# Graph network kernel: the edge network's first layer on the attributes, worked out in the second message passing in place of the attention

**Trace summary.** The page is one execution under the profiler, slowest core; times in us unless marked ns, Lnnn a source line. Parts: engine busy times, 40 slices in busy tenths (PEclk is TensorE's granted clock), DMA queues, the critical chain, the costliest instruction groups (busy, mean ns, idle before and its releaser), DMA issues. The chain is left out here.

```text
span 4564.1 us, 65938 instructions
## 1 busy us (share of the span) xinstructions
PE 4076.8 (89%) x16821; PEld 2284.3 (50%) x16821; DVE 3406.7 (75%) x9321; ACT 2709.6 (59%) x7220; POOL 2830.7 (62%) x2744
## 2 busy tenths in 40 slices
PE   7999969999999989699667988888989999999967
PEld 3456635555555545466454444444445555555543
DVE  8523349999999978577637888888888888888873
ACT  3222238888888831233446777777777777777720
POOL 3777767777777721033406777877778777777700
PEclk9999989999999999899888999999999999999988
DMA  5351138888888822467658999999999899898853
GB/s 185 117 185 54 47 131 259 254 253 253 255 258 255 249 95 63 163 200 227 224 205 253 225 228 220 223 223 224 221 228 221 212 218 223 216 215 211 182 176 131
DMA packets 368713, 910.66 MB, mean 200 GB/s; under 512 B 60879, under 2 KB 113086, under 8 KB 368089
## 3 DMA queue, kind: packets, MB, share of 16 engines
q0 software_dynamic: 209424, 663.87, 56.1%
q1 hardware_dynamic: 148287, 222.61, 14.8%
q10 hardware_dynamic: 10650, 20.19, 1.2%
HBM read 679.00 MB, written 227.92 MB: 199 GB/s over the span
## 5 line engine op out<-in xcount | busy, mean ns | idle before, releaser
L2197 POOL DMA_INDIRECT mid_acc<-m_out,m_il x416 | 693.7, 1668 | 143.8 <-issue 112.1
L2593 PE MATMUL m_pws<-m_w_s,m_hid 32*128 32x512 f32 x832 | 471.2, 647 | 146.7 <-DVE m_msg L2273 126.7
L2187 POOL DMA_INDIRECT m_drow<-mid_drow,m_ig x416 | 420.6, 1011 | 277.5 <-issue 113.3
L878 POOL DMA_INDIRECT s_kv<-mid_kv_rows,keep_slot x440 | 423.6, 963 | 189.0 <-PE s_pm L1105 125.8
L418 POOL DMA_INDIRECT mid_slots<-sort_rec,f_row x416 | 422.1, 1015 | 141.5 <-issue 96.3
L1105 PE MATMUL s_pm<-s_kv,keep_free 128*128 128x260 f32 x1760 | 466.3, 388 | 47.9 <-ACT s_kv L1022 38.9
L2601 PE MATMUL m_pm<-m_msg,m_same 128*128 128x512 f32 x832 | 487.1, 668 | 8.3 <-ACT m_out L2423 7.8
L2486 PEld LDWEIGHTS m_pip<-keep_ident,m_drow 128*128 128x128 f32 x2496 | 364.3, 202 | 242.8 <-issue 201.2
L2187 POOL DMA_INDIRECT m_srow<-mid_srow,m_ig x416 | 402.8, 968 | 126.9 <-issue 122.3
L2594 PE MATMUL m_pwf<-m_w_f,m_hid_f 32*128 32x512 f32 x832 | 476.6, 654 | 0.0
L1086 PE MATMUL s_pq<-queries_q,s_sameT 128*128 x880 | 464.7, 610 | 0.5 <-DVE s_kv L909 0.4
(11 more groups left out here) (399 smaller groups left out, 8613.5 us busy)
## 6 DMA issues: line engine op xcount, KB each, us to landing
mid_ys<-e_y SPq DMA_DIRECT2D x57, 256.0 KB, 3.5
e_line<-in_src_lines POOLq DMA_DIRECT2D x52, 256.0 KB
m_line<-in_src_lines SPq DMA_DIRECT2D x104, 128.0 KB, 6.0
m_xT<-mid_xhT SPq DMA_DIRECT2D x100, 128.0 KB, 6.1
g_a<-mid_acc SPq DMA_DIRECT2D x50, 256.0 KB, 3.5
keep_w<-in_w SPq DMA_DIRECT2D x16, 512.0 KB, 8.8
s_kv<-mid_kv_rows,keep_slot POOLq DMA_INDIRECT x440, 5.2
mid_slots<-sort_rec,f_row POOLq DMA_INDIRECT x416, 2.1
```

The lines of the kernel that those rows point to most:

```text
L878: pool.indirect_dma_start(kv[:, t % R, :], None, io["kv_rows"], bass.IndirectOffsetOnAxis(ap=keep.slot[:, t, 0:1], axis=0),).then_inc(s_g[ ...
L2187: pool.indirect_dma_start(row, None, table, bass.IndirectOffsetOnAxis(ap=ig[:, n, t:t + 1], axis=0),).then_inc(s_g[t % S], 16)
L2197: pool.indirect_dma_start(io["acc1"][k % NACC], bass.IndirectOffsetOnAxis(ap=il[:, t:t + 1], axis=0), out[:, k % R, :], None, compute_op=A ...
L2593: pe.matmul(pws[k % 2][:], hid[lanes, par, :], w_s2[lanes, :], start=True, stop=True)
```

**Timings so far.**

| | us |
|---|---|
| median of 3 runs | 4549.26 (4547.31 to 4566.43) |
| the profiled execution | 4566.09 |
| its span, from the first to the last instruction | 4564.1 |
| attention, by its stretch in the profile | 640 to 1626 |
| second message passing, by its stretch | 2386 to 4343 |

**Task.**

```python
# layer 0: attention over the edges of each receiver, 8 heads
att = jnp.einsum('mhd,mhd->mh', Q[receivers], K[senders]) / np.sqrt(DK)
msg = softmax_by_receiver(att)[..., None] * V[senders]
agg = segment_sum(msg, receivers)

# layer 1: message passing; ssp(x) = softplus(x) - log 2
w = ssp(edge_attr @ W_f1) @ W_f2 * (ssp(s0 @ W_s1) @ W_s2)
w1, w2, w3, w4 = jnp.split(w, 4, axis=-1)
out0 = w1 * x0e * sh0 + w4 * (einsum('eum,em->eu', x1e, sh1) / sqrt(3))
out1 = w2 * x0e * sh1 + w3 * x1e * sh0
out = segment_sum(merge(out0, out1), edge_dst)
```

**Patch.** The first layer on the attributes leaves the attention with all that belongs to it: the load, the four products, ScalarE's four steps, VectorE's step, the store and the waits on the shared bank. In the message passing `hid_f` is gone. Its place in SyncE's queue takes the load of the attributes. The bank `ph` has 256 columns for 128: `hidden` first multiplies a group's attributes into columns 128 to 255 (four products 32x32 with 128 columns) and then, behind the wait for `ipT`, makes the node part as before in columns 0 to 127. The three steps of `soften` and VectorE's `hidden` are unchanged in number and work on all 256 columns; L2594 takes its operand from `hid`. The buffer `away` is gone: the distances are written into `same`, where the comparison then works in place. So the first distance of a group waits for the sums of the tile before, and the comparison waits for nothing but the distances. Four loads of `w_f1` join the small weights.

```diff
@@ attend0
-                def attributes(i):
-                    need(sp, s_pf, i - 1)
-                    sp.dma_start(attr[:, i % 2, :], io["attr"][i]).then_inc(s_attr[i % 2], 16)
-
-                def hidden_out(i):
-                    sp.wait_ge(s_hid, i + 1)
-                    sp.dma_start(io["hid_f"][i], hid[:, i % 2, :]).then_inc(s_out[i % 2], 16)
...
-                    if (i := step(t, 8)) is not None:
-                        vec.wait_ge(s_soft, 3 * (i + 1))
-                        need(vec, s_out[i % 2], 16 * (i // 2))
-                        vec.scalar_tensor_tensor(hid[:, i % 2, :], pre[:], 0.0, soft, ALU.max, ALU.add).then_inc(s_hid, 1)
...
-                    for n in range(4):
-                        if (i := step(t, 3 + n)) is not None:
-                            soften(i, n)
...
-                    for k in range(4):
-                        rows = slice(HID * k, HID * (k + 1))
-                        ins = pe.matmul(pz[rows, :], w_f1[rows, :], attr[rows, i % 2, :], start=True, stop=True)
-                    ins.then_inc(s_pf, 1)
...
-                    need(pe, s_pre, layers)
@@ edges1
-        line, away = s.sb("line", [P, G, B, P], I16), s.sb("away", [P, 2, B, P])
+        line = s.sb("line", [P, G, B, P], I16)
...
-        soft, hid = s.sb("soft", [P, P]), s.sb("hid", [P, 2, P])
+        soft, hid = s.sb("soft", [P, 2 * P]), s.sb("hid", [P, 2, 2 * P])
...
-                    need(sp, s_wm, EU * (b - 1))
-                    sp.dma_start(hid_f[:, b % 2, :], io["hid_f"][b]).then_inc(s_hf[b % 2], 16)
+                def attributes(b):
+
+                    need(sp, s_h, EU // B * (b - 1))
+                    sp.dma_start(attr[:, b % 2, :], io["attr"][b]).then_inc(s_attr[b % 2], 16)
...
+                    act.dma_start(w_f1[HID * n:HID * (n + 1), :], io["w_f1"][:, :]).then_inc(s_w, 16)
...
-                        need(act, s_same, q - 1)
-                    ins = act.activation(away[:, q % 2, a, :], line[:, q % G, a, :], ACT.Abs, bias=keep.src[:, B * q + a:B * q + a + 1],
+                        need(act, s_seg, B * (q - 1))
+                    ins = act.activation(same[:, q % 2, a, :], line[:, q % G, a, :], ACT.Abs, bias=keep.src[:, B * q + a:B * q + a + 1],
                                          scale=-1.0)
...
-                    need(act, s_seg, B * (q - 1))
-                    act.activation(same[:, q % 2], away[:, q % 2], ACT.Relu, scale=-1.0, bias=1.0).then_inc(s_same, 1)
+                    act.activation(same[:, q % 2], same[:, q % 2], ACT.Relu, scale=-1.0, bias=1.0).then_inc(s_same, 1)
...
                     q = 4 * b + k // B
+                    need(pe, s_hid, q)
+                    pe.wait_ge(s_attr[b % 2], 16 * (b // 2 + 1))
+                    for n in range(B):
+                        rows = slice(HID * n, HID * (n + 1))
+                        pe.matmul(ph[rows, P:2 * P], w_f1[rows, :], attr[rows, b % 2, P * (k // B):P * (k // B + 1)], start=True, stop=True)
                     pe.wait_ge(s_ipT, q + 1)
-                    need(pe, s_hid, q)
...
-                    pe.wait_ge(s_hf[b % 2], 16 * (b // 2 + 1))
                     need(pe, s_msg, t - 1)
-                    pe.matmul(pws[k % 2][:], hid[lanes, par, :], w_s2[lanes, :], start=True, stop=True)
-                    pe.matmul(pwf[k % 2][:], hid_f[turned, b % 2, cols], w_f2[turned, :], start=True, stop=True).then_inc(s_wm, 1)
+                    pe.matmul(pws[k % 2][:], hid[lanes, par, 0:P], w_s2[lanes, :], start=True, stop=True)
+                    pe.matmul(pwf[k % 2][:], hid[turned, par, P:2 * P], w_f2[turned, :], start=True, stop=True).then_inc(s_wm, 1)
```

More of the change, by code:

```diff
@@ L800, in attend0 @@
         away, awayT = free[:, 3 * D:4 * D].rearrange("p (a n) -> p a n", a=4), free[:, 4 * D:5 * D]
-        soft, numbers, nident = free[:, 5 * D:6 * D], free[:, 6 * D:6 * D + P], free[:, 6 * D + P:6 * D + 2 * P]
+        numbers, nident = free[:, 6 * D:6 * D + P], free[:, 6 * D + P:6 * D + 2 * P]
         kv = s.sb("kv", [P, R, D + ACCW])
@@ L820, in attend0 @@
             "distances", "same", "first_heads", "last_heads", "sums", "added"))
[L821 to L828, removed]
         def scores(t):
@@ L857, in line_in @@
                     sp.dma_start(line[:, q % NL, :], lines[q:q + 1, :]).then_inc(s_line[q % NL], 16)
-                for q in range(NL):
+                for q in range(G):
                     line_in(q)
[L861 to L872, removed]
             @block.gpsimd
@@ L1123, in _ @@
                         sums(t - SUM)
-                    if (i := step(t, 2)) is not None:
-                        first_layer(i, q)
-                        layers += 1
 def over_dims(half):
@@ L2093, in edges1 @@
         msg, same, out = s.sb("msg", [P, 2, D]), s.sb("same", [P, 2, B, P]), s.sb("out", [P, R, D])
-        pip, ph, pm, px = s.ps("pip", [P, D]), s.ps("ph", [P, P]), s.ps("pm", [P, D]), s.ps("px", [P, D])
+        pip, ph, pm, px = s.ps("pip", [P, D]), s.ps("ph", [P, 2 * P]), s.ps("pm", [P, D]), s.ps("px", [P, D])
         pws, pwf = ([s.ps(f"{n}{k}", [P, D]) for k in range(2)] for n in ("pws", "pwf"))
@@ L2097, in edges1 @@
         s_ig, s_il = s.sem("gather_ix"), s.sem("lead_ix")
-        s_line, s_hf = ([s.sem(f"{n}{g}") for g in range(r)] for n, r in (("line", G), ("hidden_f", 2)))
+        s_line, s_attr = ([s.sem(f"{n}{g}") for g in range(r)] for n, r in (("line", G), ("attributes", 2)))
         s_x = [s.sem(f"xT_in{k}") for k in range(2)]
@@ L2164, in _ @@
                         if g == 0:
-                            hidden_in(0)
+                            attributes(0)
                     h, part = g // ahead - 1, g % ahead
@@ L2171, in _ @@
                     if g % 4 == 3 and g // 4 + 1 < EB:
-                        hidden_in(g // 4 + 1)
+                        attributes(g // 4 + 1)
                     if g == ahead * (NT + 2) + 1:
@@ L2225, in _ @@
                 vec.memset(kvs[:], 0.0).then_inc(s_kvs, 1)
-                vec.wait_ge(s_w, 160)
+                vec.wait_ge(s_w, 224)
                 vec.tensor_scalar(w_c[:], w_c[:], 1.0 / 3.0, None, ALU.mult).then_inc(s_pre, 1)
@@ L2366, in _ @@
                 act.preload_act_table_set("natural_log_exp_and_others")
-                act.wait_ge(s_w, 160)
+                act.wait_ge(s_w, 224)
                 def scaled(b, k):
@@ L3057 @@
     "drow": [NP, DW],
-    "hid_f": [EB, P, D],
 }
```

32 lines of the change are left out of this document (4 added, 28 removed).

**Outcome.** Change in run time: -0.57%.

Seven executions of each kernel on one chip: before 4555.9 us in the median (4547.3 to 4566.4), changed 4528.7 us (4515.9 to 4540.6). The ratio is 0.9943, interval 0.9923 to 0.9964: 26 us or 0.6% faster, where 25 us (0.55%) were forecast. The predicted 4524 lies 5 us under the measured median, within the range.

A forecast was written before the change was run, and what follows sets the result against it. The attention was taken to run at its groups' pace, with TensorE busiest, and the message passing at GpSimd's queue. -30 us in the attention plus 5 for catching up gave -25: 4549.3 to 4524 us, range 4510 to 4556.

The forecast's parts named there:

- The bound: Attention groups fall from 8.85 to 8.55 us, saving 30 us; GpSimd's queue, 36.5 us per 8 tiles, sets the message passing.
- Rival C: Attention gets no shorter, its products only filling time the maxima leave anyway: 0 + 5 us, 4554; chance 0.05.
- Part of this is a port.: Attention: VectorE's step with two SBUF operands holds up GpSimd's multiplication, 0.5 us, as part of the 30 us gain.
- the +27 us of the other reading: Message passing: if VectorE's step held up GpSimd's queue 0.5 us, 104 times, the sum would be +27 instead of -25.
- TensorE's new products: Message passing: four 32x32 products a group cost 0.45 us, 47 us in all, partly filling a wait.
- VectorE's 0.13 a group: Message passing: VectorE's hidden-value step on twice the columns costs 0.13 us more a group, 14 us in all.
- The change of the tile's shape: Message passing: one more shape change a group; if each of 104 drained TensorE, the sum would be -3 instead of -25.
- rival A: Message passing: margin too thin, 36.8 us per 8 tiles, +27 us; net -3 us, 4546; chance 0.33.
- ScalarE: Message passing: three wider steps cost 0.31 us a group, 32 in all; the distance's wait at most 41; idle time covers.
- The price of the catching up: Message passing: after late gathers lost distance returns slower, so 8 waits for hidden sums lengthen by 0.6 us each: +5 us.
- The margin: Message passing: new work stays hidden while the compute side, 35.1 becoming 36.3 us per 8 tiles, stays below GpSimd's 36.5.
- rival B: Message passing: TensorE becomes the bound, 1.4 us a group, 38.2 against 36.5 us; net +58, 4607; chance 0.12.

The follow-up runs named there:

- The message passing alone: Kernel before, its attention still making and storing hidden values that nobody reads, with the changed kernel's message passing: 4561.0 us, ratio 1.0008.
- Four sets: Changed kernel with the four attribute products of each message-passing group made four times, same values: 4524.4 us, ratio 0.9922 against the kernel before.
- eight: Changed kernel with the four attribute products of each message-passing group made eight times: 4610.6 us, ratio 1.0103 against the kernel before.
- the attention alone: Changed kernel's attention with the message passing of before, reading raw attributes for hidden values: 4514.2 us (0.9902), again 4522.9 us (0.9914), against the kernel before.
- two: Changed kernel with the four attribute products of each message-passing group made twice: 4519.0 us, ratio 0.9907 against the kernel before.
- one operand in SBUF: Kernel before, VectorE's last first-layer step in the attention summing one SBUF operand instead of adding two: 4564.7 us in one execution.

**Why the prediction was right, and which steps of it were not.**

*The bound.* Right for the attention. There the groups went to 8.57 us (8.55 forecast), and the stage got 30.3 us shorter (30 forecast, 29.4 and 31 by its two ways of working). That the stage had shown its own end state after the last first layer was the best row there was. Rival C is out: 930 against 959 us from the first maximum to the last.

*"Part of this is a port."* Wrong as to time. The port is real, 0.5 us on one multiplication, but GpSimd is idle over 2 us of such a group (9.12 - 6.82); without the hold-up the group took the same 9.12 us. The number was not touched, since it had been read from the length of the group and not from GpSimd's line. The second half of that paragraph holds as far as rows go: GpSimd's instructions in the message passing are no longer than before (1659, 1014, 966 ns against 1668, 1011, 968), and the +27 us of the other reading did not come.

*TensorE's new products.* 0.45 us a set forecast, 0.35 measured to the next product; on the cadence of 8 tiles all additions together made 35.1 to 35.7 us, where 36.3 were forecast. Two terms were too large: the products were taken for 0.9 us per 8 tiles and cost at most the 0.6 that all additions make, and VectorE's 0.13 a group, though right in size (415 against 290 ns), does not stand in that chain in full. The change of the tile's shape was weighed with an idle loader of 0.34 us ahead of the new loads. None is seen there; 0.20 us stand behind them, inside the 0.35. Their price is the difference between the first set and a repeated one, 0.35 against 0.22, that is 0.13 us. The rule of the Trainium skill that a change of the tiling mode drains the engine ("TensorEngine Tiling (Array Packing)", key properties) may be that 0.13 us; it is far from what would have made rival A.

*ScalarE.* Its three steps take 384, 417 and 417 ns where they took 278, 310 and 310: +0.32 us a group, forecast 0.31. Its wait for the distances is 21.5 us in 64 groups (at most 41 forecast), and with the wait undone the time stayed. Right, and hidden.

*The price of the catching up.* The step that failed, though the sum did not hang on it. +5 us were forecast from 8 waits for hidden sums that a late gather brings about and that the new work makes longer. The waits got shorter (12.5 us against 35.5). And in the trace of before it is a stretch at half clock that stands ahead of them. Of the 8 waits in the body one is of 0.3 us; the other seven, 1.1 to 6.6 us and 27.3 in all, each end within 12 us of such a stretch. The wait of 4.22 us that ends at 3944.1 follows this one:

```profile
3921.90:3935.50 13.60, 13.60 (x27) 5.88 (x26) 9.29 (x33) 6.05 (x15) 11.07 (x9) 0.50 0.89 187
```

The rows of the prediction had the mean clock of the stage, 0.96, and it did not use it. The size of the term is another matter. The message passing alone gave +4 us within -3 to +10. At about the same time at half clock the stage took 1941.8 and 1942.1 us in two profiles without the new work (147 us at half clock), and 1949.4 and 1949.3 in two with it (147 and 154). By these few profiles the price is some 7 us, and less time at half clock (119 to 136 us in the three profiles of the changed kernel) gives a part of it back. If +5 is near that, it is by luck, since the mechanism told for it is not what the trace shows. I also named the wrong length: 1920 us was the length of my window, and the stage from first to last instruction was 1955.7 us. The right statement would have been 1960; it was 1942.5 in the first profile and 1945.6 and 1949.0 in the next two.

*The margin.* The rule, compute side against GpSimd's 36.5 us, is not refuted, but its prices and its fastest pace were wrong. I said that rival B decides "from 0.7 us a group on". Four sets hold TensorE for 1.01 us a group and cost nothing that can be told; eight cost 80 us. The cadence grew by 0.44 us a set for 8 tiles, and with four sets it stands only 0.5 us above GpSimd's. What the sum left out is that neither side ran at its own pace on the average: in the half with the queries 8 tiles took 37.5 us before, against 35.1 at the fastest and 36.5 for GpSimd, since five of its 36 groups held a stretch at half clock. With more work on TensorE there were fewer of these. Rivals A and B did not come about because the four products hold TensorE for 0.35 us a group, and not the 0.7 of A or the 1.4 of B.

*The sum.* Against the shared executions of before the whole change gave -27, -30 and -36 us in three batches, the attention alone -43 and -35, so rather -30 than -25. The forecast of 4524 started from the median of three executions; from the seven, 4555.9, the same -25 is 4531, 2 us over the measured 4528.7. Where the spare 5 us come from is not shown. In the attention the granted clock was 0.995 or 0.996 in every profile, so it had no part there; in the stages behind it, it may have one.

**What to carry to other kernels.**

Split a busy share by stage, then look in each stage for the stretch that already runs without the work that is to be moved; its length per group is the forecast, and an engine's busy time beside it tells whose turn it is in each group. Where work is moved under a queue that sets the pace, look first at the granted clock of that stage, group by group: a group with half clock in it took up to 26.9 us where the others took 17.3 to 18.9, so the mean pace is not that of the instructions, and work for TensorE can change it. Then let the dose decide: two and four sets cost nothing that could be told from the scatter, eight cost 80 us. And an instruction that is visibly held up (0.62 us become 1.12) costs nothing until the group in which it stands gets longer by it.

**What the runs showed of the hardware that was not expected.**

- The four products 32x32 with 128 columns, 8 records, cost 0.35 us ahead of the next product the first time and 0.22 us for each repetition in a row (1.01 us for four sets). Of the 0.35, 0.20 us are an idle loader at the change to the next shape.
- The message passing varies by 17 us between executions with the same instructions (1942.1 and 1959.1 for the attention alone, twice), while the attention repeats within 0.3 us in its new form. The granted clock goes with it. The five profiles with the stage as before took 1941.8 and 1942.1 us with 147 us at half clock (an estimate from the stage's mean clock), 1955.7 with 178, and 1959.1 and 1959.3 with 191. The attention had a clock of 0.995 or 0.996 in all. A difference of 10 us in the first stage would show in one profile; in the second it takes many executions, or a look at the clock.
- More work for TensorE went with less time at half clock: 178 us before, 119 with one set of products, 106 with two, 65 with four, 55 with eight.
- The stage between the attention and the message passing, which the change does not touch, took 180.1, 181.1 and 180.6 us in the three profiles whose attention still holds both the products and a VectorE step of 0.67 us (before, the message passing alone, one operand in SBUF), and 169.9 to 177.8 us in the eleven others. The addresses in DRAM are not it: with the array kept it was 172.5. Here too the clock goes with the length: 57 to 61 us at half clock in those three, 41 to 44 in the two shortest (169.9 and 170.2), and over all fourteen the two go together with a correlation of 0.93. Whether the change has a part in that clock stays open; by the profiles it is some 3 to 10 us of what the change gave.
